# Reordering GpSimd, ScalarE, VectorE and TensorE work in a software-pipelined attention and expert layer

## The diff under test

It changes only the order of work on four engines; every instruction stays. On GpSimd, the gather of tile 0 comes ahead of the remainders, and the candidates of tile 2 and the gather of tile 1 come ahead of the third parts. On ScalarE, the first parts move from units 12 and 14 to units 13 and 20, and the second parts from units 20 and 21 to 23 and 24. On TensorE, the weights of a unit come ahead of the transposes of `yi` and of the similarities in the same unit. On VectorE, one-hots 14 and 15 move behind the sums of squares, one-hot 16 moves in between the steps of the inverse root, and the second `normalise` moves behind two expert-weight steps.

```diff
--- before.py
+++ after.py
@@ -533,17 +533,17 @@
                 if late is not None:
                     candidates(late, 0)
                     candidates(late, 1)
+                    gather(late, 0)
                 if nxt is not None:
                     rests(nxt, 0)
                     rests(nxt, 1)
                 if late is not None:
-                    gather(late, 0)
+                    candidates(late, 2)
+                    gather(late, 1)
                 if nxt is not None:
                     third_parts(nxt, 0)
                     third_parts(nxt, 1)
                 if late is not None:
-                    candidates(late, 2)
-                    gather(late, 1)
                     candidates(late, 3)
                     gather(late, 2)
                     gather(late, 3)
@@ -692,14 +692,14 @@
                         normed(late)
                     if late is not None and n in (8, 9):
                         similarities(late, n - 8)
-                    if nxt is not None and n in (12, 14):
-                        first_parts(nxt, (n - 12) // 2)
+                    if nxt is not None and n in (13, 20):
+                        first_parts(nxt, (n - 13) // 7)
                     if n == 12 and late is not None:
                         norm1_rows(late)
                     if n == 13 and oldest is not None:
                         norm2_rows(oldest)
-                    if nxt is not None and n in (20, 21):
-                        second_parts(nxt, n - 20)
+                    if nxt is not None and n in (23, 24):
+                        second_parts(nxt, n - 23)
                     if late is not None and n in (14, 17):
                         similarities(late, 2 + (n - 14) // 3)
                     if nxt is not None and n in QK_STEPS:
@@ -974,17 +974,17 @@
                         transpose_selection(late)
                     if nxt is not None and step in QK_STEPS:
                         transpose_stack(nxt, QK_STEPS.index(step), b)
-                    if step == 7 and late is not None:
-                        transpose_yi(late)
-                    if late is not None and step in SIMS_STEPS:
-                        project_similarities(late, SIMS_STEPS.index(step))
                     if older is not None and step in WEIGHT_STEPS:
                         part = WEIGHT_STEPS.index(step)
                         weights(older, part)
                         if part == 23 and late is None and b is None:
                             expert_outputs(older, range(2), OV, 4)
+                    if step == 7 and late is not None:
+                        transpose_yi(late)
                     if b is not None and u == 1 and g:
                         transpose_o(b, g - 1)
+                    if late is not None and step in SIMS_STEPS:
+                        project_similarities(late, SIMS_STEPS.index(step))
                     if b is not None and u == UNITS - 1 and g < NG - 1:
                         attend(b, g)
                 if nxt is not None and shifted:
@@ -1329,14 +1329,14 @@
                 one_hots(hot(8, 10))
                 if late is not None:
                     normalise_o(late, NG - 1)
-                one_hots(hot(10, 16))
+                one_hots(hot(10, 14))
                 if nxt is not None:
                     squares_summed(nxt)
+                one_hots(hot(14, 16))
                 if older is not None:
                     weighted_one_hots(older, 1)
                 if late is not None:
                     norm1_moments(late)
-                one_hots(hot(16, 17))
                 if oldest is not None:
                     norm2(oldest)
                 if nxt is not None:
@@ -1346,9 +1346,9 @@
                 first = AT_QK if nxt is not None else AT_NORM1 if late is not None else AT_NORM2
                 last = AT_NORM2 if oldest is not None else AT_NORM1 if late is not None else AT_QK
                 if nxt is not None or late is not None or oldest is not None:
-                    roots(turn, slice(first.start, last.stop), hot(17, 20))
+                    roots(turn, slice(first.start, last.stop), hot(16, 20))
                 else:
-                    one_hots(hot(17, 20))
+                    one_hots(hot(16, 20))
                 if late is not None:
                     norm1(late)
                 if oldest is not None:
@@ -1360,9 +1360,6 @@
                     apply_weights(older, 0)
                 if late is not None:
                     top_keys(late, 0)
-                if nxt is not None:
-                    normalise(nxt, 1)
-                if late is not None:
                     top_keys(late, 1)
                 if older is not None:
                     apply_weights(older, 1)
@@ -1370,6 +1367,8 @@
                     normalise_o(b, 0)
                 if older is not None:
                     weighted_one_hots(older, 2)
+                if nxt is not None:
+                    normalise(nxt, 1)
                 if late is not None:
                     top_pairs(late, 0)
                 if older is not None:
```

## The computation

```python
def attn(x):                                   # x: 16 x 512 x 128
    q, k, v = split_heads(x @ w_qkv.T)         # 16 heads of 8
    q, k = rope(rms_norm(q, q_norm_w)), rope(rms_norm(k, k_norm_w))
    a = softmax(causal(einsum('bhqd,bhkd->bhqk', q, k) * 8 ** -0.5))
    return merge_heads(einsum('bhqk,bhkd->bhqd', a, v)) @ w_proj.T

def ffn(x):                                    # 8 heads, 32 keys a side, 1024 experts
    xn = rms_norm(x, norm_w)
    q = (xn @ w_q.T).reshape(b, t, 8, 2, 128)
    s1, i1 = top_k(einsum('bthd,hkd->bthk', q[..., 0, :], keys[:, :, 0, :]), 8)
    s2, i2 = top_k(einsum('bthd,hkd->bthk', q[..., 1, :], keys[:, :, 1, :]), 8)
    fs, pk = top_k(s1[..., :, None] + s2[..., None, :], 8)   # over the 64 pairs
    fi = take(i1[..., :, None] * 32 + i2[..., None, :], pk)
    hidden = gelu(einsum('btd,bthkd->bthk', xn, expert_down[fi])) * relu(fs)
    return einsum('bthk,bthkd->btd', hidden, expert_up[fi])

x = layernorm(x + attn(x))
out = layernorm(x + ffn(x))
```

## The kernel as it stood

| what | value |
|---|---|
| time, median of 3 | 1565.52 us (1563.67 to 1565.96) |
| the profiled execution | 1563.67 us, span 1561.8 us |
| busy: PE, DVE, ACT, POOL | 1319.7, 1361.5, 913.2, 641.6 us |
| chain that ended last | PE 59%, ACT 16%, DVE 15%, issue 8%, POOL 2% |
| one steady iteration, 709.4 to 798.0 us | 88.6 us: PE 79.96, DVE 82.19, ACT 58.07, POOL 40.83 busy, granted clock 0.94 |
| 32 value products (L825) of the first and of the third group of heads in that iteration | 2.34 us each |

### One profiled run, no edit

One profiled execution on the slowest core, in us unless ns is written; L12 is line 12 of the kernel. 1 busy time (PEld: TensorE's weight loads), 2 busy tenths in 40 slices (PEclk: granted clock), 3 DMA queues, 4 the chain that ended last, 5 costly groups with the idle time before them and its releaser, 6 DMA issues.

```text
span 1561.8 us, 54994 instructions
## 1 busy us (share of the span) xinstructions
PE 1319.7 (84%) x20786; PEld 973.6 (62%) x21008; DVE 1361.5 (87%) x6598; ACT 913.2 (58%) x1486; POOL 641.6 (41%) x1024
## 2 busy tenths in 40 slices
PE   5666788889898988989898989989898888878677
PEld 4333466676666757666676757666675766556567
DVE  5337799999999999999999999899999999699995
ACT  3566766666766667666766766666666766443110
POOL 4225262452716344462725354371725455050500
PEclk9898999989999999999999999999999999998686
DMA  3000000000000000000000000000000000000000
GB/s 88 8 8 8 8 10 9 16 3 9 17 9 16 9 16 10 16 3 9 16 9 16 9 16 3 9 16 9 16 9 16 3 16 3 2 17 1 9 2 17
DMA packets 30004, 18.80 MB, mean 12 GB/s; under 512 B 1840, under 2 KB 29232, under 8 KB 29744
## 3 DMA queue, kind: packets, MB, share of 16 engines
q1 hardware_dynamic: 29744, 15.23, 3.4%
HBM read 11.04 MB, written 4.19 MB: 10 GB/s over the span
## 4 chain that ended last, share of the span: by engine, by line
PE 59%; ACT 16%; DVE 15%; issue 8%; POOL 2%; ACTq 0%; DVEq 0%; POOLq 0%
PE G L925 10%; PE OV L825 10%; PE G L936 7%; PE F L881 6%; ACT prob L646 6%; PE S L811 5%; PE F L891 4%; PE S L813 4%; PE S L761 3%; DVE onehot L1280 3%; PE F L861 2%; PE S L750 2%; DVE topi L1226 2%; ACT kT_odd L630 2%; ACT stack L608 1%
## 5 line engine op out<-in xcount | busy, mean ns | idle before, releaser
L646 ACT ACTIVATE prob<-S 128x512 f32<-128x512 f32 x640 | 372.1, 597 | 150.4 <-PE S L813 140.7
L925 PEld LDWEIGHTS G<-whot,onehot 128*128 128x128 bf16 x12288 | 363.9, 97 | 85.7 <-issue 42.0
L925 PE MATMUL G<-whot,onehot 128*128 128x16 bf16 x12288 | 382.2, 170 | 25.9 <-DVE whot L1305 20.2
L1280 DVE TENSOR_TENSOR onehot<-lo_no,elo 128x1024 bf16<-128x1024 uint16 x512 | 363.5, 763 | 0.5
L455 POOL TENSOR_TENSOR gat<-qk_r,cosw 128x256 f32<-128x256 f32 x64 | 46.9, 733 | 548.7 <-DVE whot L1305 331.3
L813 PE MATMUL S<-causal,ident_b 128*128 128x128 bf16 x1024 | 197.4, 226 | 50.4 <-ACT prob L646 15.9
L825 PE MATMUL OV<-prob,vp 128*9 128x512 f32 (+3 forms) x2048 | 181.6, 503 | 27.6 <-ACT prob L646 24.2
L508 POOL TENSOR_TENSOR gat<-gat,cande 128x1280 f16<-128x1280 f16 x64 | 168.6, 2635 | 52.0 <-DVE gat L1248 52.0
L575 ACT ACTIVATE hid<-F 128x512 f32<-128x512 f32 x128 | 76.6, 598 | 178.8 <-PE F L881 178.8
L1226 DVE FIND_INDEX8 topi<-topv,sims 128x8 uint16<-128x32 f32 x1024 | 166.2, 185 | 0.0
L825 PEld LDWEIGHTS OV<-prob,vp 128*9 128x9 f32 x2048 | 53.6, 99 | 146.1 <-issue 102.1
(11 more groups left out here) (144 smaller groups left out, 2421.5 us busy)
## 6 DMA issues: line engine op xcount, KB each, us to landing
xa<-in_L_attn_x SPq DMA_DIRECT2D x16, 256.0 KB, 2.8
xr<-in_L_attn_x SPq DMA_DIRECT2D x16, 256.0 KB, 2.8
out<-r SPq DMA_DIRECT2D x15, 256.0 KB, 2.3
onehot<-in_L_ffn_expert_down SPq DMA_DIRECT2D x1, 512.0 KB, 5.4
up<-in_L_ffn_expert_up SPq DMA_DIRECT2D x1, 512.0 KB, 7.5
onehot<-in_L_ffn_keys SPq DMA_DIRECT2D x1, 256.0 KB, 4.5
out<-r SPq DMA_DIRECT2D x2, 128.0 KB, 1.8
onehot<-in_L_attn_w_qkv SPq DMA_DIRECT2D x1, 192.0 KB, 3.1
```

The costliest lines, as they stand in the source:

```text
L646: act.activation(dst, src, ACT.Exp, scale=SCALE).then_inc(exp_done.sem, 1)
L925: last = nc.tensor.matmul(bank[:, 16 * i:16 * i + 16], onehot[:, row, :], whot[:, t, w_part, :], start=(w_part == 0), stop=(w_part == 2))
L1280: return dve.tensor_tensor(onehot[:, row:row + 8, :].rearrange("p t (c i) -> p t c i", i=2), lo, e, ALU.is_equal)
```

## Expected

TensorE and ScalarE taking turns were taken to bound each iteration. About 3 us more path, 1.5 back and perhaps 0.5 from the clock gave +1.0 us over 14 iterations, +14 us: 1579 us, range 1556 to 1600.

## Measured

New time over old: 1.0119, so slower.

The changed kernel took 1585.62 us, median of 4 (1584.29 to 1587.21), against 1565.74 us for the kernel before: a ratio of 1.0119, 95% interval 1.0087 to 1.0152. It is slower by 19.9 us, or 1.2%.

A forecast was written before the change was run, and what follows sets the result against it.

The forecast's parts named there:

- What bounds the kernel: Steady iteration of 88.6 us: set by TensorE and ScalarE taking turns; GpSimd's waits cost nothing while the stack is complete in time.
- The chain: From the second group's value products' end to the stack's transposes, through GpSimd: nearly 12 us against 8.75, about 3 us more.
- What comes back ahead of it: Second group's value products start about 1.5 us earlier, as two ScalarE copies leave a stretch where TensorE waits.
- The clock: TensorE's clock falls less often: perhaps 0.5 us less per iteration; up to 2.1 us might return on the second value products.
- The sum: Per iteration +1.5 us, less perhaps 0.5 for the clock: +1.0 over 14 iterations with both batches, +14 us.
- The other orders as nothing: VectorE's earlier one-hots and later normalisation and TensorE's reordered weights move equal work behind waits: counted as nothing.

## Review

### Why the prediction was right, and which of its steps missed

The forecast was +14 us. The main cause of the measured +19.9 us is the place of one pair of ScalarE copies: the first parts of the second half of queries and keys moved from unit 14 to unit 20, behind the second group's value products (the 32 matmuls that apply the attention weights of a group of heads). GpSimd then has remainders, candidates, a gather and third parts left to do in a row, and TensorE, which needs the whole stack at unit 27, waits 2.3 to 3.0 us for it in each steady iteration, 41.1 us in all. Moving that pair alone back to unit 16 in the changed kernel gave 1550.96 us, 34.7 us less, and TensorE's waits for the stack fell to 12.0 us.

**What bounds the kernel.** The prediction said that TensorE and ScalarE set the iteration and that GpSimd costs nothing as long as the stack is ready. Right: GpSimd's new order alone, with the copies early, took 1561.43 us against 1565.8, and in the iteration looked at its chain ended 1.6 us ahead of TensorE.

**The chain.** Forecast: nearly 12 us from the end of the second value products to the transposes of the stack, against 8.75 before. Measured: 12.2 (768.07 to 780.27), so the path grew by 3.45 us. The sum of single durations held since nothing on the chain waits for anything else once the remainders have begun. Its largest miss is the candidates, 3.1 us where 2.6 were taken.

**What comes back ahead of it.** Forecast: 1.5 us, as the copies leave the stretch where TensorE waits for ScalarE. Measured from the start of the iteration to the start of those products: 46.21 us before (710.14 to 756.35), 44.44 after (721.29 to 765.73), 1.8 us less.

**The clock.** Mis-sized, and only one of its two sides was told. The prediction allowed 0.5 us for a clock that falls less often. In two iterations of three of the changed kernel, the second value products ran at 2.34 us in place of 4.45, which gives 2.1 us; in the third they still took 4.45, and that iteration lasted 91.3 us against 89.0 and 89.3. The prediction did not say that the new wait itself would cost clock: behind a wait of 3.02 us for the stack, its 16 transposes took 1.89 us against 0.61 and 0.62 for 8 each before, and the 20 matmuls on the gathered numbers 2.29 against 1.30. The granted clock shows it (columns: us; busy us and instructions of PE, PEld, DVE, ACT, POOL; granted clock; DMA share; GB/s). Three stretches of the changed kernel, the start of the wait, its end with the work behind it, and the third value products:

```profile
777.30:778.30 1.00, 0.00 (x0) 0.00 (x0) 1.00 (x14) 0.59 (x1) 1.00 (x3) 1.00 0.00 0
778.60:785.20 6.60, 4.92 (x61) 4.42 (x62) 6.42 (x32) 3.54 (x4) 6.52 (x14) 0.50 0.00 0
787.30:789.60 2.30, 2.30 (x33) 0.80 (x34) 2.30 (x3) 0.00 (x0) 0.83 (x1) 1.00 0.00 0
```

The clock falls within the wait to half, 1.2 GHz, stays there for the work behind it, and is full, 2.4 GHz, again when the third products start. The Trainium skill, "TensorE: Matmul & The Clock Gate", section "HAM oscillation — how this bites in real kernels", tells of a matmul kernel that waits for a transfer ahead of each tile: the wait throttles the array again, and the next tile starts cold. This case's rows show the same for a wait on another engine: 0.50 behind a wait of 3.02 us. In the kernel before, the clock fell without a wait of that length. TensorE's longest between 740 and 755 us is 1.33 us, and then the second value products ran at half:

```profile
755.00:761.00 6.00, 5.12 (x37) 1.44 (x36) 5.84 (x58) 0.78 (x3) 2.61 (x1) 0.50 0.00 0
```

**The sum.** Forecast: +1.0 us in each of 14 iterations, 14 us. Measured: +1.29 us in each of 12 steady ones, 15.4 us, and 5.3 us at the start and the end. By parts, as the mean of the three iterations from 721.29 to 990.94 against the one from 710.14 before: the chain +3.3, what comes back ahead of it -1.7, the faster second products -1.4 (2.1 in two of three), and the rest of the iteration, from the start of the transposes, +1.0, in sum +1.2. The last two are the clock's, as far as the rows tell, and the sum had -0.5 for it. The mechanism was right, but that the number of an iteration came so close is partly luck: a gain forecast too small by 0.9 us and a cost of 1.0 us left out cancel.

**The other orders as nothing.** The prediction counted VectorE's and TensorE's new orders as moving work of equal size. That is wrong for them by themselves: the kernel before with these orders alone took 1576.69 us, 0.61% slower. Its trace shows ScalarE waiting 0.90 us ahead of unit 14's copies for the later normalisation. In the changed kernel that wait is absent, since the copies come later still.

**The parts don't add.** Alone against before: ScalarE's places +97 us (1662.6), GpSimd's order -4, VectorE's and TensorE's orders +11, which sums to +104; together they give +20. GpSimd's new order takes the gathers out from behind the late remainders: TensorE waits 101.7 us for gathers with ScalarE's places alone and 8.2 us in the changed kernel. And the late copies make the late normalisation harmless. Pairs of the three parts were not run, so how much of the difference is each is open.

Why the changed kernel with unit 16 is 15 us faster than the kernel before, and 10 us faster than GpSimd's order alone, was not split further. Its trace shows the second value products at 2.34 us in two of three steady iterations and at 3.7 to 3.9 in the third, where the kernel before has 4.2 to 4.45 in nearly all; that this is all of the gain is not shown.

### What to carry to other kernels

In a pipeline of engines with fixed orders, follow each moved instruction to the next meeting point of the engine that sets the pace, and add up all that the helper engine does between, other tasks' work included: here 12 us of work had a place for 8.75. A helper with 60% idle time can still be late. Then ask where the new wait puts the stretch at the slow clock: with the third parts put back ahead of the candidates and the gather, TensorE had a wait of 2.9 us one unit later and the kernel took 22 us more, with costly matmuls in the slow stretch. Time the parts of a reordering together as well as alone: +97, -4 and +11 us became +20 here.

### What the runs showed of the hardware

TensorE's clock fell to half within waits of 3.02 and 2.88 us on GpSimd, and where the slow stretch lay set much of the price. With the wait at unit 27 the clock was at half from 778.6 to 785.2 and the third value products behind it ran at full clock (2.34 us); with it at unit 28, in the kernel with the third parts put back, it was at half from 790.5 to 800.5 and they took 4.45 us.

GpSimd's small additions take 0.25 us or 0.7 us, by what VectorE runs beside them. In the kernel before, the same addition:

```profile
767.45 0.25 POOL L500 TENSOR_TENSOR candv<-topv 128x32 f32<-128x32 f32 x1
...
774.35 0.69 POOL L500 TENSOR_TENSOR candv<-topv 128x32 f32<-128x32 f32 x1
```

What VectorE ran beside each:

```profile
767.37 0.18 DVE L1226 FIND_INDEX8 topi<-topv,sims 128x8 uint16<-128x32 f32 x1
...
772.19 2.75 DVE L1280 TENSOR_TENSOR onehot<-lo_no,elo 128x1024 bf16<-128x1024 uint16 x4
```

Beside the top-8 searches the addition is fast; beside the one-hots, which compare two tiles in SBUF (on-chip memory), it is slow. Over the whole trace, the additions of this size that the timeline lists singly took 0.24 to 0.26 us beside searches (222 of them) and 0.69 to 0.76 beside the one-hots and their weighting (113). The Trainium skill, "GPSIMD Engine Reference", section "8. Key points", says that GpSimd shares its SBUF interfaces with VectorE and contends with VectorE instructions in a two-port mode or with two SBUF inputs. The rows agree, by a factor of 2.8. It was a side matter here: the candidates on the chain to the stack ran mostly beside searches and took 3.1 us (771.97 to 775.03).
